# A two-layer decoder: attention scores by row tiles of TensorE, retention without transposes, values through ScalarE, one projection folded into the next

**Profile.** The page is one execution under the profiler, slowest core; times in us unless marked ns, Lnnn a source line. Parts: engine busy times, 40 slices in busy tenths (PEclk is TensorE's granted clock), DMA queues, the critical chain, the costliest instruction groups (busy, mean ns, idle before and its releaser), DMA issues.

```text
span 145.4 us, 3233 instructions; the slowest of 8 cores (139.9 to 145.4 us)
## 1 busy us (share of the span) xinstructions
PE 116.1 (80%) x1288; PEld 85.1 (59%) x1288; DVE 95.6 (66%) x283; ACT 41.0 (28%) x111; POOL 19.7 (14%) x40
## 2 busy tenths in 40 slices
PE   0488986989768799659893698978887699999990
PEld 0365874668557799557672576755665442393280
DVE  5037979586969857747974558688958432477743
ACT  4420322505033333514352450518050300015000
POOL 4002006500033033332000500000000400000011
PEclk9999999689995999977999659999999857999999
DMA  4469899998200000000000000000000000000001
GB/s 105 116 190 300 250 363 308 323 318 308 113 0 0 0 5 2 0 0 0 5 2 0 0 0 5 0 5 0 0 5 0 0 5 0 0 0 7 0 0 36
DMA packets 4742, 10.06 MB, mean 69 GB/s; under 512 B 1396, under 2 KB 3576, under 8 KB 4216
## 3 DMA queue, kind: packets, MB, share of 16 engines
q1 hardware_dynamic: 3736, 9.43, 20.7%
q10 hardware_dynamic: 992, 0.43, 1.1%
HBM read 9.73 MB, written 0.13 MB: 68 GB/s over the span
## 4 chain that ended last, share of the span: by engine, by line
PE 59%; DVE 20%; ACT 6%; issue 5%; POOL 4%; DMA 3%; SPq 1%; POOLq 0%; DVEq 0%
PE s_S L735 8%; PE f_S L735 5%; PE f_Y L766 4%; PE f_T L747 4%; PE f_S L871 4%; DMA s_yT<-in_xT 3%; DVE f_rz L1189 3%; PE f_T L871 3%; PE s_T L871 2%; PE s_S L871 2%; POOL s_rstd L1426 2%; DVE s_mx L1180 2%; DVE s_P L1183 2%; PE s_T L747 2%; DVE s_x L1238 2%
## 5 line engine op out<-in xcount | busy, mean ns | idle before, releaser
L1426 POOL TENSOR_TENSOR f_rstd<-f_ve,con 128x1 f32<-128x1 f32 x6 | 3.3, 548 | 92.5 <-DVE f_ve L1232 92.5
L975 ACT ACTIVATE f_PT<-f_T 128x512 f32<-128x512 f32 x8 | 4.8, 598 | 26.4 <-PE f_T L747 26.4
L735 PE MATMUL f_S<-f_K,f_Q 128*128 128x256 f32 x24 | 8.1, 472 | 0.7 <-DVE f_K L1121 0.7
L1180 DVE TENSOR_REDUCE f_mx<-f_S 128x8 f32<-128x512 f32 x8 | 5.5, 686 | 4.4 <-PE f_S L735 4.3
L802 PE MATMUL f_M<-con,f_x 128*128 128x128 f32 x5 | 1.7, 335 | 7.8 <-DVE f_x L1238 7.8
L1189 DVE RECIPROCAL f_rz<-f_Y 128x64 f32<-128x64 f32 x8 | 4.5, 558 | 5.1 <-PE f_Y L766 4.6
L990 ACT ACTIVATE f_xT<-f_M 128x128 f32<-128x128 f32 x5 | 1.4, 277 | 22.5 <-PE f_M L802 22.5
L735 PE MATMUL s_S<-s_K,s_Q 128*128 128x256 f32 x24 | 7.6, 447 | 0.0
L747 PE MATMUL f_T<-con,f_P 128*128 128x128 f32 x40 | 6.2, 278 | 1.0 <-ACT f_PT L975 0.7
L735 PEld LDWEIGHTS f_S<-f_K,f_Q 128*128 128x128 f32 x24 | 5.5, 235 | 2.2 <-DVE f_K L1121 0.9
L735 PEld LDWEIGHTS s_S<-s_K,s_Q 128*128 128x128 f32 x24 | 5.5, 235 | 1.8 <-issue 0.6
(11 more groups left out here) (326 smaller groups left out, 297.2 us busy)
## 6 DMA issues: line engine op xcount, KB each, us to landing
tw_sb<-in_ff_tw SPq DMA_DIRECT2D x2, 2048.0 KB
w_sb<-in_moe_w SPq DMA_DIRECT2D x2, 1024.0 KB, 11.6
sq<-in_squares SPq DMA_DIRECT2D x1, 704.0 KB, 12.7
base<-in_ff_w SPq DMA_DIRECT2D x2, 256.0 KB
row<-in_rows SPq DMA_DIRECT2D x1, 388.0 KB, 11.0
sq<-in_squares SPq DMA_DIRECT2D x3, 128.0 KB, 5.0
sq<-in_squares SPq DMA_DIRECT2D x1, 256.0 KB, 7.4
row<-in_rows SPq DMA_DIRECT2D x1, 128.0 KB, 7.3
```

What stands on the lines that cost most here:

```text
L735: last = mm(S[:, 256 * qh:256 * qh + 256].rearrange("p (j k) -> p j k", k=SEQ), u.Q[:, 2 * b + qh, :, :].rearrange("p g q -> p (g q)"), (u ...
L975: fn(o, i, ACT.Exp, scale=SCALE).then_inc(s.sem["free_T"], 1)
L1180: v.tensor_reduce(mx, S[:, :].rearrange(rows8, k=SEQ), AX.X, ALU.max).then_inc(s.sem["rowmax"], 1)
L1426: tt(u.rstd[:, :], u.ve[:, :], C("neghalf"), ALU.pow).then_inc(s.sem["rstd"], 1)
```

**Old kernel.**

| what | value |
|---|---|
| time, median of 3 | 147.3 us (146.3 to 148.8) |
| profiled execution | 147.42 us |
| its span, slowest core | 145.4 us (cores 139.9 to 145.4) |
| busy TensorE | 116.1 us, 80% |
| busy VectorE | 95.6 us, 66% |
| busy ScalarE | 41.0 us, 28% |
| busy GpSimd | 19.7 us, 14% |
| granted TensorE clock, by core | 0.916 to 0.962 |

**Reference program.**

```python
x = LN(x + causal_attention(x))                # a0: 16 heads of 8
x = LN(x + cross_attention(x, ctx, mask))      # c0
x = LN(x + top2_of_8_experts(x))               # m0, relu squared
# r1: retention
q, k = rotary(x Wq + bq), rotary(x Wk + bk);  v = x Wv + bv
decay = exp(-sigmoid(gamma)[h] * max(t - s, 0))
x = LN(x + silu(x Wg + bg) * (((q k^T) / sqrt(8) * decay) v))
h = causal_attention(x)                        # s1, with biases, ends in "@ Wo1 + bo1"
x = LN(x + cross_attention(h, ctx, ctx))       # c1, begins with "h @ Wq2 + bq2"
x = LN(x + feed_forward_with_generated_weights(x))   # f1
```

**Patch.** Scores: the queries are kept plain, one tile of 128 columns for both batches, written by one activation. A score matmul takes 32 rows and 64 columns of the array: the first half of the heads of both batches fills banks S and M, four matmuls, then the second half four more, behind a wait for the first four. The mask follows with the bfloat16 matmul. One maximum runs over both banks, and the subtraction, transposes and exponentials go by bank. One `ps` step sums the exponentials of both batches, with one reciprocal, and one `pv` step multiplies the values.

Retention: the blocks are made of the queries and the plain operand is the keys, so the scores come out with keys in the partitions, are multiplied by the decay and go to the value product with no transposes. The gate is computed in transposed form, and the residual is added by TensorE.

Values of the other four stages are copied by ScalarE without bias; their bias is added later, through the output projection. The output weights of s1 are multiplied into the query weights of c1 once (`fuse1`, `fuse2`), so s1 ends at its value product. The causal mask and the decay exponents are made on the chip from an iota instead of loaded.

```diff
 # TensorE, "qk"
-                        for qh in range(2):
-                            last = mm(S[:, 256 * qh:256 * qh + 256].rearrange("p (j k) -> p j k", k=SEQ), u.Q[:, 2 * b + qh, :, :].rearrange("p g q -> p (g q)"),
-                                      (u.Kc if l in CROSS else u.K)[:, :, b, :], start=l not in MASKED, stop=l not in MASKED or qh == 1)
+                        for hi in range(2):
+                            at = slice(256 * hi, 256 * hi + 256)
+                            if hi:
+                                if due := w.done(s, "half", stage):
+                                    pe.wait_ge(s.sem["half"], due.count)
+                            for q in range(GB):
+                                for n, bank in enumerate((S, M)):
+                                    g = slice(64 * hi + 32 * n, 64 * hi + 32 * n + 32)
+                                    last = mm(bank[64 * q:64 * q + 64, at].rearrange("p (j k) -> p j k", k=SEQ), u.Q[g, 64 * q:64 * q + 64],
+                                              (u.Kc if l in CROSS else u.K)[g, :, q, :], start=True, stop=l not in MASKED)
+                            if hi == 0:
+                                last.then_inc(s.sem["half"], 1)
+                            if l in MASKED:
+                                hide = (u.mbias if l == "c0" else causal_b)[:, :].unsqueeze(1).to_broadcast([128, 4, SEQ])
+                                for bank in (S, M):
+                                    last = mm(bank[:, at].rearrange("p (j k) -> p j k", k=SEQ), ident_b[:, :], hide, start=False, stop=True)
+                        last.then_inc(s.sem["scored"], 1)
...
 # TensorE, "ps" and "pv"
+                        for jp in range(2):
+                            for g in range(4):
+                                last = mm(T[32 * g:32 * g + 32, 0:GT], C("ones")[:, 32 * jp:32 * jp + 32], u.PT[:, g % 2, g // 2, jp, :],
+                                          start=(jp == 0), stop=(jp == 1))
...
+                        for j in range(4):
+                            for g in range(4):
+                                for q in range(GB):
+                                    p = slice(64 * q, 64 * q + 64)
+                                    last = mm((T, Y)[q][32 * g:32 * g + 32, 0:SEQ], u.Vr[p, g, j, :, :].rearrange("p a d -> p (a d)"),
+                                              u.PT[p, g % 2, g // 2, :, :].rearrange("p a (c q) -> p (a c) q", q=SEQ)[:, j, :],
+                                              start=(j == 0), stop=(j == 3))
...
 # TensorE, queries of c1
+                        mq = mm(S[:, 0:GT], wfused[:, :] if l == "c1" else W(l + "q"), X[:, :], start=True, stop=True)
...
 # ScalarE, queries and values
-                        for g in range(4):
-                            p = slice(32 * g, 32 * g + 32)
-                            i = src[p, :].rearrange("p (a q) -> p a q", q=32)
-                            o = u.Q[p, :, g, :]
...
+                            fn(u.Q[:, :], S[:, 0:GT], ACT.Copy).then_inc(s.sem["free_S"], 1)
+                    elif name in ("projv", "vv"):
+
+                        act.wait_ge(zeroed_v, STREAMS * PAIR)
+                        if due := w.done(s, "full_Y", stage):
                             act.wait_ge(s.sem["full_Y"], due.count)
+                        for j2 in range(2):
+                            i = Y[64 * j2:64 * j2 + 64, 0:GT].rearrange("p (m a d) -> p m a d", a=2, d=HD)
+                            last = fn(value_blocks(u.Vc if name == "vv" else u.V, j2), i, ACT.Copy)
...
 # VectorE, softmax
+                        v.tensor_reduce(u.mx[:, :], s.psum[:, 0:2, :].rearrange("p n (h k) -> p (n h) k", k=SEQ), AX.X, ALU.max).then_inc(s.sem["rowmax"], 1)
...
+                        v.reciprocal(u.rz[:, :], T[:, 0:GT]).then_inc(s.sem["free_T"], 1)
...
+                        tt(u.yT[:, :], Y[:, 0:GT], u.rz[:, :], ALU.mult).then_inc(s.sem["free_Y"], 1)
```

More of the change, by code:

```diff
@@ L168, in work @@
         if l == "r1":
-            return [("PE", 340, first, "Y", ""), ("ACT", 230, [], "", "Y")]
-        return [("PE", 660, first, "Y", ""), ("DVE", 810, [], "", "Y")]
+            return [("PE", 700, on(("qk", 0), ("qs", 0), ("projv", 0)), "TY", ""), ("DVE", 300, on(("gate", 0)), "", "TY")]
+        return [("PE", 400, on(("tp", 0), ("tp", 1), ("vv" if l in CROSS else "projv", 0)), "Y", ""), ("DVE", 300, on(("ps", 0)), "", "Y")]
     if s == "oproj":
-        first = on(*(("pv", q) for q in range(GB)))
@@ L236, in merged @@
     steps = {stage: work(stage) for stage in STAGES}
+    owner = lambda w, stage: 0 if stage[0] in SHARED else w
     after = {}
@@ L254, in merged @@
     ended, bank, free = {}, {}, dict.fromkeys(engines, 0.0)
-    todo = [(w, stage, i) for w in range(STREAMS) for stage in STAGES for i in range(len(steps[stage]))]
+    todo = [(w, stage, i) for w in range(STREAMS) for stage in STAGES if owner(w, stage) == w for i in range(len(steps[stage]))]
     started = []
@@ L260, in merged @@
             engine, ns, first, take, give = steps[stage][i]
-            waits = ([(stage, i - 1)] if i else []) + [(f, len(steps[f]) - 1) for f in first]
-            if any((w,) + x not in ended for x in waits) or any(bank.get((w, m), 0) is None for m in take):
+            waits = ([(w, stage, i - 1)] if i else []) + [(owner(w, f), f, len(steps[f]) - 1) for f in first]
+            if any(x not in ended for x in waits) or any(bank.get((w, m), 0) is None for m in take):
                 continue
             at = max([free[engine], EARLIEST.get(stage, 0)]
-                     + [ended[(w,) + x] + HOP[steps[x[0]][x[1]][0]] for x in waits]
+                     + [ended[x] + HOP[steps[x[1]][x[2]][0]] for x in waits]
                      + [bank.get((w, m), 0) + 60 for m in take])
@@ L651, in emit @@
                             pe.wait_ge(made, 1)
+                        if l == "c1":
+                            if due := w.done(streams[0], "free_T", ("fuse2", "c1", 0, k)):
+                                pe.wait_ge(streams[0].sem["free_T"], due.count)
                         wait_source(s, l, k, w)
-                        if due := w.before(s, "free_M", stage):
-                            pe.wait_ge(s.sem["free_M"], due.count)
-                        mq = mm(M[:, 0:GT], W(l + "q"), X[:, :], start=True, stop=True)
+                        if due := w.before(s, "free_S", stage):
+                            pe.wait_ge(s.sem["free_S"], due.count)
+                        mq = mm(S[:, 0:GT], wfused[:, :] if l == "c1" else W(l + "q"), X[:, :], start=True, stop=True)
                         if l == "r1":
@@ L677, in emit @@
                         mm(T[:, 0:GT], W(l + "k"), u.ctxT[:, :], start=True, stop=True).then_inc(s.sem["full_T"], 1)
+                    elif name == "projv" and l == "r1":
+                        pe.wait_ge(loaded2, 16)
+                        wait_source(s, l, k, w)
+                        if due := w.before(s, "free_Y", stage):
+                            pe.wait_ge(s.sem["free_Y"], due.count)
+                        mm(Y[:, 0:D], X[:, :], W("r1v"), start=True, stop=True).then_inc(s.sem["full_Y"], 1)
                     elif name in ("projv", "vv"):
@@ L699, in emit @@
                         last.then_inc(s.sem["full_Y"], 1)
+                    elif name == "cols":
+                        if due := w.done(s, "natural", ("natural", l, 0, k)):
+                            pe.wait_ge(s.sem["natural"], due.count)
+                        if due := w.before(s, "free_T", stage):
+                            pe.wait_ge(s.sem["free_T"], due.count)
+                        mm(T[:, 0:1], R("bg_r"), ident[:, 0:1], start=True, stop=True)
+                        for n in range(2):
+                            last = mm(T[:, n + 1:n + 2], bvn[:, n, :], ident[:, 0:1], start=True, stop=True)
+                        last.then_inc(s.sem["full_T"], 1)
+                    elif name == "fuse1":
+                        pe.wait_ge(loaded2, 16)
+                        if due := w.done(s, "free_T", ("cols", "r1", 0, k)):
+                            pe.wait_ge(s.sem["free_T"], due.count)
+                        if due := w.before(s, "free_T", stage):
+                            pe.wait_ge(s.sem["free_T"], due.count)
+                        nc.tensor.transpose(T[:, 0:128], W("s1o"), ident)
+                        mm(T[:, 128:129], W("s1o"), colx[:, 1:2], start=True, stop=True).then_inc(s.sem["full_T"], 1)
+                    elif name == "fuse2":
+                        if due := w.done(s, "free_T", ("fuse1", "c1", 0, k)):
+                            pe.wait_ge(s.sem["free_T"], due.count)
+                        if due := w.before(s, "free_T", stage):
+                            pe.wait_ge(s.sem["free_T"], due.count)
+                        mm(T[:, 0:128], woT[:, :], W("c1q"), start=True, stop=True)
```

(173 more changed lines are left out.)

534 lines of the change are left out of this document (231 added, 303 removed).

**Estimate beforehand.** It took TensorE (59% of the chain), then VectorE (20%), to bound the kernel. Scores 6 us net, softmax end 3, retention 3, folding and queries 3 plus 1 made 16 us; about 4 back left 135.5 us, range 129 to 142.

**Outcome.** New time over old: 1.035, so slower.

The changed kernel took 152.4 us in the median of 4 runs (151.9 to 156.5), the kernel before 147.0 us beside it (146.3 to 148.8): ratio 1.035, 95% interval 1.024 to 1.046. Medians are of all executions; ratios, and the times called counted, leave out those in which one die ran slow at a lower clock or that lie over 1.5% above the kernel's fastest.

The account below looks back on a forecast made before the run.

Parts of the forecast that it names:

- the later maximum: Attention stages: one maximum over both batches before anything follows costs about 0.6 us each, cutting the scores' 9 us to 6.
- The scores halve if the row groups run side by side: Scores in five attention stages: some 2 us off the chain per stage, 9 us in all, before the maximum's cost.
- the 0.9 of the sum: Score matmuls on TensorE: 0.9 us less per stage and stream if row groups run side by side.
- The 1.71 us row: Masked stage at 84 us: the first of three score stretches on the chain, 1.71, 1.32 and 0.86 us.
- About 4 us come back: Stages: about 4 us of the 16 lost to VectorE as limit, exponentials sharing ScalarE with values, and TensorE's lower clock.
- the softmax's end: Four stages: one round of sums, double-width reciprocal and product replaces two, about 0.8 us each, 3 us.
- retention: Retention stage: loses its transposes, copies and second gate step, about 3 us.
- the folded projection: Between s1 and c1: folding the s1 output, together with the single query write, takes out about 3 us.
- the single query write: One activation instead of four of 0.36 us: with the folding about 3 us between s1 and c1, 1 us elsewhere.
- The strongest way to the slower side: Scores on TensorE: queued row groups add about 1.7 us per stage and stream, ending near 149 us; slower overall 0.05.

**Why the prediction was wrong.**

The forecast was 135.5 us, faster; the kernel took 152.4 us, 3.5% slower than before. The main cause: the score matmuls in tiles of 32 rows left TensorE at 1.2 GHz through nearly all the scores of three of the five attention stages (a0, c0, s1) and much of what follows them. What shows it is a run with fills: four unread 128-row matmuls ahead of the first stream's transpose behind each layer norm, mostly where TensorE would wait. With them the changed kernel went from about 152 to about 143 us in the executions that the ratio counts (ratio to the kernel before 1.035 without, 0.973 with), and from 152.4 to 146.1 in the medians of all. So 6 to 9 us of the 17 by which the forecast was off hung on the clock.

The second cause is about as large. With score matmuls of 128 rows put back alone, the kernel took 152.3 us in the median at a granted clock of 0.92, about that of the kernel before, and a core 146.7 us in the mean against 143.0. So in the changed kernel the columns saved by the tiles and the clock lost with them about cancelled (by the one execution of 128 rows that a ratio would count, 149.2 us, the tiles even cost 2.7), and the other parts of the change, meant to gain 10 us less 3 for the later maximum, cost 3 to 4 us.

- *The scores halve if the row groups run side by side: 9 us.* The condition held: four matmuls of 32 rows take 0.59 us at 2.4 GHz, wait included, so a stream's scores take about 1.2 us, where the kernel before took two stretches of 0.86 us at that clock. That is 0.5 us per stream and stage, not the 0.9 of the sum. And in a0, c0 and s1 nearly all of them ran at 1.2 GHz, 1.06 us for four. The 1.71 us row read ahead of the forecast was a stage's first scores at the lower clock; in the rows after it (1.32, 0.86 us) the clock came back. The forecast did not ask whether it would come back with the new tiles. It doesn't in a0. First and last stretch of scores there (start us, us, what), the changed kernel, then 128 rows put back:

```profile
7.93 1.13 PE L800 MATMUL f_psum<-f_K,f_Q 32*64 32x256 f32 x8
...
12.73 1.13 PE L800 MATMUL s_psum<-s_K,s_Q 32*64 32x256 f32 x8
```

```profile
7.86 1.98 PE L800 MATMUL f_psum<-f_K,f_Q 128*64 128x256 f32 x8
...
12.93 1.09 PE L800 MATMUL s_psum<-s_K,s_Q 128*64 128x256 f32 x8
```

  On all eight cores of the changed kernel all four stretches of a0 took 1.13 us; with 128 rows the last two took 1.09 us, the length at 2.4 GHz, on all eight.
- *About 4 us come back, in part because a less busy TensorE runs longer at the lower clock.* Here is the step that failed. The loss was foreseen, but far too small, and for a reason that did not hold. The estimated time at 1.2 GHz went from about 20 to 46 us per core, and 6 to 9 us hung on it. TensorE was not less busy: its records fill 121.1 us of the span against 116.1 before, and in c0 it was busy for 4.00 of 4.00 us at 0.50. With as many score columns as before, the form with 128 rows got its clock back during the scores of c0 and took 152.3 us; the form with 32 rows and each matmul issued twice did not get it back there and took 162.3 us. Columns, order and waits of the scores are alike in these two, so the form of the matmul is what kept the clock down there.
- *About 10 us from the softmax's end, retention, the folded projection and the single query write.* Also too much. With 128 rows put back alone, at the clock and with the score columns of before, retention and s1+c1 took what they took before to within 0.2 us, and a0, c0 and m0 took 2.3, 1.7 and 1.1 us longer (medians of the cores of one execution). With the fills besides, at a clock of 0.953 to 1.000, the kernel took 145.6 us, 0.989 of the kernel before: retention and s1+c1 were 2.1 us shorter each, but a0 was 2.8 and m0 1.9 us longer. a0 was longer by 2.3 us or more in every kernel with the change. In the two with 128 rows the last two stretches of its scores ran at 2.4 GHz on all cores, as before the change, so there it is the rest of the change and not the form of the scores.
- *The loss in a0* was not in the sum at all. Part of it shows in the timeline of the changed kernel, core 0 (start us, us, engine, line, operation, idle before and its releaser):

```profile
22.36 1.04 POOL L1520 TENSOR_TENSOR s_km<-s_mW1b,con 128x512 f32<-128x512 f32 x1 [3.12 <-DVE s_mW1b L1185]
...
22.74 0.15 DVE L1322 TENSOR_SCALAR f_ve<-f_mv 128x1 f32<-128x1 f32 x1
...
23.36 0.55 POOL L1531 TENSOR_TENSOR f_rstd<-f_ve,con 128x1 f32<-128x1 f32 x1
...
23.95 0.41 DVE L1328 TENSOR_SCALAR f_x<-f_psum,f_mv,f_rstd 128x128 f32<-128x128 f32 x1 [0.44 <-POOL f_rstd L1531]
...
24.80 0.68 DVE L1201 TENSOR_TENSOR f_Kc<-f_psum,f_km 128x512 f32<-128x512 f32 x1
...
25.62 0.30 PE L893 MATMUL f_psum<-con,f_x 128*128 128x128 f32 x1 [2.24 <-DVE f_Kc L1201]
```

  GpSimd still builds the second stream's mask when the variance is ready at 22.89, so the layer norm waits 0.47 us. Then x is ready at 24.36, but its transpose now goes to bank T, which holds the keys of c0 until VectorE has taken them, at 25.48, and starts at 25.62: 1.3 us more. In the kernel before the same transpose starts 0.05 us after x is ready. This is read from the trace; no run took it out.
- *The strongest way to the slower side, row groups that run one after another, ending near 149 us,* did not happen. The direction came out that way by another road. Its price was wrong too: with two column groups side by side, eight matmuls whose row groups queue take four rounds of 256 columns, as many as the four matmuls before, so it would have cost nothing instead of 1.7 us.

What stays open: why the clock held in c0 on some cores and fell on others in one execution; why in retention and c1 it was up while the same tiles ran; what makes c0 and m0 longer with 128 rows put back; what part of the 7 us between 142.9 us (with the fills) and the forecast is still the clock, 0.94 in the mean there. The fills were not tried in the kernel before, whose estimate is 20 us at 1.2 GHz, so how much of their gain is open to it too is not known. The Trainium skill, page "TensorE: Matmul & The Clock Gate", section Part 1, says that the lower clock is the default and that activity releases it. The runs agree that added 128-row matmuls raise it; they also show a stretch of 4.00 us with 4.00 us of TensorE busy, in c0 of the changed kernel, at 0.50 throughout.

**What to carry to other kernels.**

A cut in TensorE's columns is worth what the clock lets through: read the granted clock of the stage, and ask whether the new form of the matmuls will still raise it, ahead of counting columns. Where a kernel has small tiles behind an idle stretch, a few unread full matmuls into a free bank, in the time that TensorE waits anyway, are a cheap test; here they were worth 6 to 9 us. And take a sum of removed work as the most that can come of it: put each term on the chain, and look for the bank or queue that the new order has two stages share.

**What the runs showed that I had not expected.**

- In s1 of the changed kernel, with scores in tiles of 32 rows and 64 columns, TensorE was busy for 11.65 of 12 us (88 to 100) at a granted clock of 0.50, 0.50 and 0.56 by thirds. With 128 rows put back in the same place the clock read 0.50 for 4 us (88 to 92) and 1.00 from there. The windows (stretch, its length, busy us of PE, PEld, DVE, ACT, POOL, granted clock, DMA share, GB/s), the changed kernel first:

```profile
88.00:92.00 4.00, 4.00 (x28) 1.11 (x28) 1.92 (x2) 0.00 (x0) 0.00 (x0) 0.50 0.00 0
92.00:96.00 4.00, 3.65 (x31) 2.67 (x28) 3.13 (x5) 1.68 (x5) 0.00 (x0) 0.50 0.00 0
96.00:100.00 4.00, 4.00 (x55) 3.64 (x58) 0.72 (x2) 2.22 (x5) 0.00 (x0) 0.56 0.00 0
```

```profile
88.00:92.00 4.00, 4.00 (x19) 1.71 (x18) 0.64 (x1) 0.37 (x1) 0.00 (x0) 0.50 0.00 0
92.00:96.00 4.00, 4.00 (x43) 1.98 (x40) 2.51 (x3) 0.14 (x1) 0.00 (x0) 1.00 0.00 0
```

- The same tiles can also run at 2.4 GHz. In the kernel with fills a stretch of four took 0.59 us in s1, and on core 2 the clock was 1.00 through all of c0. In the changed kernel itself most of them did so in retention and all in c1, as the chain of waits shows (start us, us, what: the first in retention, the last in retention, the first in c1):

```profile
74.19 0.64 PE f_psum L800 x8
...
75.84 1.17 PE s_psum L800 x8
...
103.69 0.70 PE f_psum L800 x8
```

- The granted clock of the changed kernel's records reads 1.00 over the first 24 us, although the scores of a0 take 1.13 us for four in the timeline, as long as in stretches recorded at 0.50. There the durations are to be trusted, and the estimates of 20 and 46 us at 1.2 GHz leave this start out.
